# Four graph layers: the third layer's natural scores as an even stream, its row of maxima in the context bank, eight exponential buffers

**Profile.** How to read it: one execution, slowest core, us unless ns; L and a number is a source line. 1 busy time by engine, 2 the same in 40 slices (tenths; PEclk the granted TensorE clock), 3 DMA queues, 4 the chain that set the end, 5 groups by cost and what they waited for, 6 DMA issues and landing times.

```text
span 3642.7 us, 53154 instructions
## 1 busy us (share of the span) xinstructions
PE 2619.6 (72%) x16733; PEld 1240.9 (34%) x16837; DVE 2418.4 (66%) x6917; ACT 1664.0 (46%) x1869; POOL 793.6 (22%) x642
## 2 busy tenths in 40 slices
PE   3667965788757877569786697856967669667695
PEld 1242332423424234242333333333333333424334
DVE  4785567855677656776567765776656766578664
ACT  1453534644446444354443454544544536346352
POOL 1340024300243002330133301332014320143101
PEclk8877988889878898778897798977989779887797
DMA  2001000010000100001000010000000000000100
GB/s 70 7 1 36 1 7 6 1 36 1 7 6 1 36 1 7 6 6 31 1 7 6 11 26 1 7 6 17 20 1 7 7 21 15 1 7 1 28 9 6
DMA packets 47317, 43.19 MB, mean 12 GB/s; under 512 B 14576, under 2 KB 33648, under 8 KB 47024
## 3 DMA queue, kind: packets, MB, share of 16 engines
q1 hardware_dynamic: 47024, 39.57, 4.4%
HBM read 10.03 MB, written 4.19 MB: 4 GB/s over the span
## 4 chain that ended last, share of the span: by engine, by line
issue 55%; PE 18%; DVE 12%; POOL 10%; ACT 4%; POOLq 0%; DVEq 0%; ACTq 0%; another core or an unknown queue 0%
PE ps L1434 4%; DVE maps L908 2%; PE ps L1207 2%; PE ps L1179 2%; PE ps L1169 2%; PE ps L1160 2%; POOL rstd L384 2%; POOL bufd L414 1%; DVE maps L872 1%; PE ps L1271 1%; ACT maps L545 1%; PE ps L1221 1%; POOL arena L439 1%; POOL arena L436 1%; POOL arena L440 1%
## 5 line engine op out<-in xcount | busy, mean ns | idle before, releaser
L1003 DVE CUSTOM_DVE_ANT_0 junk<-ps,block_n 128x512 bf16<-128x512 f32 x1024 | 664.2, 686 | 368.9 <-issue 363.7
L578 ACT ACTIVATE maps<-ps 128x1024 f32<-128x1024 f32 x512 | 522.4, 1024 | 423.9 <-PE ps L1342 389.2
L532 ACT ACTIVATE parts<-maps,sd 128x1024 bf16<-128x1024 f32 x384 | 412.2, 1138 | 209.2 <-DVE maps L872 203.2
L1321 PE MATMUL ps<-arena 96*128 96x512 bf16 x1024 | 424.2, 417 | 109.5 <-DMA arena<-ones_b 78.7
L384 POOL TENSOR_TENSOR rstd<-mv,neg_half 128x4 f32<-128x4 f32 x96 | 95.7, 1011 | 1634.3 <-DVE mv L748 1634.3
L1340 PE MATMUL ps<-arena 97*128 97x512 bf16 x1024 | 398.4, 389 | 22.6 <-ACT arena L568 18.2
L908 DVE SCALAR_TENSOR_TENSOR maps<-ps,limit_t 128x1024 f32<-128x1024 f32 x256 | 301.6, 1220 | 89.0 <-PE ps L1207 87.8
L1342 PE MATMUL ps<-block_t,neg_ident_b 128*128 128x512 bf16 x920 | 355.3, 386 | 0.0
L545 ACT ACTIVATE maps<-maps 128x1024 f32<-128x1024 f32 x256 | 269.9, 1057 | 152.6 <-DVE maps L908 147.6
L1286 PE MATMUL ps<-arena,maps 128*128 128x102 bf16 x4096 | 254.3, 217 | 110.8 <-DVE maps L875 61.5
L872 DVE TENSOR_TENSOR maps<-parts,block_t 128x1024 bf16<-128x1024 bf16 x384 | 305.3, 853 | 15.7 <-ACT parts L532 8.9
(11 more groups left out here) (222 smaller groups left out, 3969.3 us busy)
## 6 DMA issues: line engine op xcount, KB each, us to landing
arena<-parts SPq DMA_DIRECT2D x768, 32.0 KB, 2.0
maps<-in_adj SPq DMA_DIRECT2D x1, 4096.0 KB, 12.9
xin<-in_x SPq DMA_DIRECT2D x8, 512.0 KB, 4.0
out_x<-xr SPq DMA_DIRECT2D x8, 512.0 KB, 3.2
wqkv<-in_L_gnn_w_qkv SPq DMA_DIRECT2D x1, 192.0 KB, 5.1
ffn<-in_L_gnn_w SPq DMA_DIRECT2D x2, 64.0 KB, 3.7
bufd<-in_L_gnn_a SPq DMA_DIRECT2D x1, 128.0 KB, 3.6
brow<-in_L_gnn_ln_g SPq DMA_DIRECT2D x2, 64.0 KB, 5.5
```

The lines of the kernel that those rows point to most:

```text
L532: sign_ready.by(act.activation(sign[:, k % 4, :], src, ACT.Sign, bias=sd[:, jt, nh + h:nh + h + 1]))
L578: p2_ready.by(act.activation(maps[:, n % 4, :].rearrange("p (a n) -> p a n", a=2), ps[:, 2 * (n % 2):2 * (n % 2) + 2, :], ACT.Exp))
L1003: nat_used.by(ve.tensor_tensor_reduce(junk[:, n % 3, :], ps[:, 6 + n % 2, :], block_n[:, it, half * HALF:(half + 1) * HALF], 1.0, -3.0e38, ...
L1321: nat_ps.by(pe.matmul(ps[:, 6 + n % 2, :], stq[0:K2, h, it * P:(it + 1) * P], stk[0:K2, h, half * HALF:(half + 1) * HALF], start=True, sto ...
```

**Starting point.**

- median of three runs: 3642.93 us (3641.87 to 3646.18)
- profiled execution, its own time: 3644.5 us
- its span: 3642.7 us
- TensorE busy, 16733 matmuls: 2619.6 us (72%)
- VectorE busy: 2418.4 us (66%)
- ScalarE busy: 1664.0 us (46%)
- GpSimd busy: 793.6 us (22%)
- mean granted TensorE clock: 0.846
- third layer, natural scores (L1321): 1024 matmuls
- third layer, exponentials (L578): 512 of 128 x 1024, 1024 ns each

**Task.**

```python
h = jnp.maximum(_layernorm(x, axis=-1), 0.0)
x = x + _L2_gnn_ref(h, adj, ...)
...
q, k, v = jnp.split(qkv, 3, axis=-1)
scores = jnp.einsum('fnhd,fmhd->fhnm', q, k) / jnp.sqrt(jnp.asarray(D, x.dtype))
mask = (adj > 0)[None, None, :, :]
scores = jnp.where(mask, scores, jnp.asarray(-1000000000.0, x.dtype))
attn = jax.nn.softmax(scores, axis=-1)
t = jnp.einsum('fhnm,fmhd->fnhd', attn, v).reshape(F, N, C)
x = _layernorm(x + t, ln1_g, ln1_b)
```

**Patch.** In the third layer, natural scores run 16 + 6 ahead of the tiles (`LEAD`), two for each tile through all heads. The row of maxima is transposed as bf16 into the bank that the next head's context will use, and ScalarE copies it after tile 5 instead of tile 6. Exponentials have eight buffers instead of four, and the value products follow one pair of tiles later; contexts move to other buffers. Rows without any neighbour keep their true maximum, so that a uniform average has to be added for them: eight matmuls with ones sum v2, ScalarE copies the sum, GpSimd spreads it (`lone2`), and VectorE adds it to each pair of heads. The first layer folds its clip bound into the weights and the exponential's scale, one mask table taking the place of `limit_t` and, in the second layer's comparison with signs, of `block_t`.

```diff
-AHEAD = [3, 3, 3, 3, 2, 2, 0, 0]
+LEAD = 6
...
# GpSimd
+                gp.wait_ge(csum2_out.sem, csum2_out.at(b, 1))
+                lone2_ready.by(gp.tensor_tensor(
+                    lone[:, :, :], empty[:, :].unsqueeze(2).broadcast_to([P, NT, H1 * F1]),
+                    csum[:, :].unsqueeze(1).broadcast_to([P, NT, H1 * F1]), ALU.mult))
...
# ScalarE
-                    p0_ready.by(act.activation(maps[:, n % 8, :], maps[:, n % 8, :], ACT.Exp))
+                    p0_ready.by(act.activation(maps[:, n % 8, :], maps[:, n % 8, :], ACT.Exp, scale=-CLIP))
...
+                act.wait_ge(csum2_ps.sem, csum2_ps.at(b, 1))
+                csum2_out.by(act.copy(csum[:, :].rearrange("p (h f) -> p h f", f=F1),
+                                      ps[:, 5, 0:H1 * 32].rearrange("p (h f) -> p h f", f=32)[:, :, 0:F1]))
...
-                        mrow_ready.by(act.copy(stq[K2:K2 + 1, h, :].rearrange("p (a n) -> p a n", a=2),
-                                               ps[K2:K2 + 1, 6:8, :]))
+                        mrow_ready.by(act.copy(stq[K2:K2 + 1, h, :], ps[K2:K2 + 1, 4 + h % 2, :].bitcast(BF16)))
...
-                        if n >= 4:
-                            act.wait_ge(pv2.sem, pv2.at(b, (n - 4) // 2 + 1))
-                        p2_ready.by(act.activation(maps[:, n % 4, :].rearrange("p (a n) -> p a n", a=2),
+                        if n >= 8:
+                            act.wait_ge(pv2.sem, pv2.at(b, (n - 8) // 2 + 1))
+                        p2_ready.by(act.activation(maps[:, n % 8, :].rearrange("p (a n) -> p a n", a=2),
                                                    ps[:, 2 * (n % 2):2 * (n % 2) + 2, :], ACT.Exp))
-                        if jt == 1 and h > 0:
+                        if jt == 4 and h > 0:
                             act.wait_ge(pv2.sem, pv2.at(b, NT // 2 * h))
-                            ctx2_out.by(act.copy(ctx2[:, h - 1, :], ps[:, 4 + (h - 1) % 2, :]))
-                        if jt == NT - 2 and h + 1 < H1:
+                            ctx2_out.by(act.copy(ctx2(h - 1), ps[:, 4 + (h - 1) % 2, :]))
+                        if jt == 5 and h + 1 < H1:
                             max_row(h + 1)
...
# VectorE, first layer (nlim_t is -2 * mask + 1; the weights carry -1 / CLIP)
-                            -CLIP, limit_t[:, c, half * HALF:(half + 1) * HALF].unsqueeze(1).broadcast_to([P, 2, HALF]),
-                            ALU.max, ALU.min))
+                            1.0, nlim_t[:, c, half * HALF:(half + 1) * HALF].unsqueeze(1).broadcast_to([P, 2, HALF]),
+                            ALU.min, ALU.max))
...
# VectorE, context(q)
-                    ctx2_nat.by(ins)
+                    reduced = mark(ins)
+                    if q == 0:
+                        ve.wait_ge(lone2_ready.sem, lone2_ready.at(b, 1))
+                    after(reduced)
+                    both = slice(2 * q, 2 * q + 2)
+                    ctx2_nat.by(ve.tensor_tensor(gsum[:, :, both, :], gsum[:, :, both, :],
+                                                 lone[:, :, :].rearrange("p t (h f) -> p t h f", f=F1)[:, :, both, :],
+                                                 ALU.add))
...
-                for h in range(H1):
-                    a = 0
-                    for jt in range(NT):
-                        if h + 1 < H1:
-                            for _ in range(AHEAD[jt]):
-                                row_max(h + 1, a)
-                                a += 1
-                            if AHEAD[jt] and a == 2 * NT:
-                                minus_max(h + 1)
+                for a in range(LEAD):
+                    row_max(1, a)
+                for n in range(H1 * NT):
+                    for k in (2 * NT + LEAD + 2 * n, 2 * NT + LEAD + 2 * n + 1):
+                        if k < H1 * 2 * NT:
+                            row_max(k // (2 * NT), k % (2 * NT))
+                            if k % (2 * NT) == 2 * NT - 1:
+                                minus_max(k // (2 * NT))
...
# TensorE, natural_scores
-                        if h:
-                            pe.wait_ge(mrow_ready.sem, mrow_ready.at(b, h))
...
# TensorE, max_row
+                    if h >= 2:
+                        pe.wait_ge(ctx2_out.sem, ctx2_out.at(b, h - 1))
+                    row = ps[K2:K2 + 1, 4 + h % 2, :].bitcast(BF16)
                     for it in range(NT):
-                        ins = pe.matmul(ps[K2:K2 + 1, 6 + it // 4, (it % 4) * P:(it % 4 + 1) * P],
-                                        mneg[:, h % 2, it:it + 1], ident_b[:, :], start=True, stop=True)
+                        ins = pe.transpose(row[:, it * P:(it + 1) * P], mneg[:, h % 2, it:it + 1], ident_b[:, :])
...
-                for a in range(2 * NT):
-                    natural_scores(0, a)
-                max_row(0)
-                scores2(0, 0)
-                scores2(0, 1)
...
+                def natural_next(k):
+                    if k < H1 * 2 * NT:
+                        natural_scores(k // (2 * NT), k % (2 * NT))
+
+                for k in range(2 * NT + 2):
+                    natural_next(k)
+                    if k == 2:
+                        for t in range(NT):
+                            ins = pe.matmul(ps[:, 5, 0:H1 * 32], ones[:, 0:P], v2[:, t, :, :].rearrange("p h f -> p (h f)"),
+                                            start=(t == 0), stop=(t == NT - 1))
+                        csum2_ps.by(ins)
+                max_row(0)
+                for k in range(2 * NT + 2, 2 * NT + 4):
+                    natural_next(k)
+                scores2(0, 0)
+                scores2(0, 1)
+                for k in range(2 * NT + 4, 2 * NT + LEAD):
+                    natural_next(k)
+                for n in range(H1 * NT):
+                    h, jt = n // NT, n % NT
+                    for half in range(2):
+                        natural_next(2 * NT + LEAD + 2 * n + half)
+                        if n + 1 < H1 * NT:
+                            scores2(n + 1, half)
+                    if jt % 2 and n >= 3:
+                        values2((n - 3) // 2)
+                    if h == H1 - 1 and jt % 2 and jt < NT - 1:
+                        turn_context(jt // 2)
+                    if jt == 5 and h + 1 < H1:
+                        max_row(h + 1)
+                values2(H1 * NT // 2 - 1)
```

More of the change, by code:

```diff
@@ L93, in program @@
         mask_t = sb("mask_t", [P, NT, N], BF16)
-        limit_t = sb("limit_t", [P, NT, N], BF16)
+        nlim_t = sb("nlim_t", [P, NT, N], BF16)
         block_t = sb("block_t", [P, NT, N], BF16)
@@ L159, in program, with ctx2 @@
             "p (u n) -> p u n", u=2)
-        ctx2 = maps[:, 4:8, :].rearrange("p t (s n) -> p (t s) n", n=HALF)
+        late2 = parts[:, :, :, :].rearrange("p a b n -> p (a b n)").bitcast(F32).rearrange("p (s n) -> p s n", n=HALF)
+        def ctx2(h):
+            if h >= 5:
+                return late2[:, h - 5, :]
+            return (hT, hT, flat(bufd[:, :, :]), flat(bufd[:, :, :]), flat(bufc[:, :, :]))[h][
+                :, (h % 2) * HALF:(h % 2 + 1) * HALF]
         sign = parts[:, :, :, :].rearrange("p a b n -> p (a b) n")[:, 0:4, :]
@@ L232, in program @@
         csum_out = signal("csum_out", 2)
+        csum2_ps = signal("csum2_ps", 1)
+        csum2_out = signal("csum2_out", 1)
+        lone2_ready = signal("lone2_ready", 1)
         g_ps = signal("g_ps", NT)
@@ L575, in batch @@
                         act.wait_ge(s2_ready.sem, s2_ready.at(b, n + 1))
-                        if n >= 4:
-                            act.wait_ge(pv2.sem, pv2.at(b, (n - 4) // 2 + 1))
-                        p2_ready.by(act.activation(maps[:, n % 4, :].rearrange("p (a n) -> p a n", a=2),
+                        if n >= 8:
+                            act.wait_ge(pv2.sem, pv2.at(b, (n - 8) // 2 + 1))
+                        p2_ready.by(act.activation(maps[:, n % 8, :].rearrange("p (a n) -> p a n", a=2),
                                                    ps[:, 2 * (n % 2):2 * (n % 2) + 2, :], ACT.Exp))
-                        if jt == 1 and h > 0:
+                        if jt == 4 and h > 0:
                             act.wait_ge(pv2.sem, pv2.at(b, NT // 2 * h))
-                            ctx2_out.by(act.copy(ctx2[:, h - 1, :], ps[:, 4 + (h - 1) % 2, :]))
-                        if jt == NT - 2 and h + 1 < H1:
+                            ctx2_out.by(act.copy(ctx2(h - 1), ps[:, 4 + (h - 1) % 2, :]))
+                        if jt == 5 and h + 1 < H1:
                             max_row(h + 1)
                 act.wait_ge(pv2.sem, pv2.at(b, NT // 2 * H1))
-                ctx2_out.by(act.copy(ctx2[:, H1 - 1, :], ps[:, 4 + (H1 - 1) % 2, :]))
+                ctx2_out.by(act.copy(ctx2(H1 - 1), ps[:, 4 + (H1 - 1) % 2, :]))
                 turn_out(hT, 8 + H1, 4)
@@ L643, in _ @@
             seq(ve.tensor_scalar(empty[:, :], rden[:, 0:NT], 0.0, None, ALU.is_equal))
```

(45 more changed lines are left out.)

**Outcome.** About level: a run takes 0.48% more time than it did.

The change made the kernel 0.5% slower: 3661.62 us (median of five runs, 3659.95 to 3663.64) against 3643.07 us beside it, ratio 1.0048, 95% interval [1.0033, 1.0062]. The profiled span is 3659.8 us, 17.1 us longer than before.

The account below looks back on a forecast made before the run. TensorE was taken to bound the third layer. Per batch, -1.5 - 1.3 - 1 + 4.8 - 2 + 0.5 gave -0.5 us, up to -2.5; eight batches -4 to -20 us, likeliest 3630 us, range 3600 to 3653.

Parts of the forecast that it names:

- TensorE bounds a head: Third layer: a head repeats every 16.31 us with TensorE hardly idle; matmuls per head stay, only waits can go.
- the even stream: Third layer, each head: with the early row of maxima, it removes 0.81 us of TensorE's waits.
- ScalarE's earlier copy: Third layer, each head: row copied before tile 6's exponential, adding 0.6 to 0.7 us wait at the scores of tile 8.
- The sum costs 4.5 to 5 us an item: Natural scores of head 0: eight fp32 products of 256 columns over v2, 4.5 to 5 us with full clock reached inside.
- The warm clock: Behind the sum over v2: TensorE's raised clock returns some 2 us in the maxima and the first scores.
- Six early scores: Third layer: six scores issued early fill idle time and save 6 x 0.22 = 1.3 us a batch.
- The later value products: Third layer, last head: value products issued later save about 1 us a batch.
- The addition of the term: End of each batch in the third layer: the added isolated-row term costs 0.5 us.
- The slow side: Sum over v2 wholly at low clock, nothing coming back: +3 us a batch, 3667 us at worst; slower had chance 0.18.

**Why the prediction was wrong.**

The prediction gave 3630 us, slightly faster, in a range of 3600 to 3653. The kernel took 3661.62 us, slower than the 3643.07 us before.

The main cause is the sum over v2, eight fp32 products with 256 columns that the term for isolated rows needs, placed behind the third natural score of each batch item. It holds TensorE for 5.07 us in the mean while VectorE has nothing to reduce (3.88 us idle in the item looked at, where the sum took 4.57), and the first exponential comes 4.0 us later in each item, 32 us in all. The runs show it from three sides. Put alone into the kernel before, the sum took it to 3671.47 us from 3644.87. Moved ahead of the natural scores, into idle time of TensorE, it left the changed kernel at 3619.48 us, 0.7% faster than before. Without the sum and the term the changed kernel took 3622.04 us.

A second loss has another cause. The first head of each item is 1.24 us longer than before, because its scores run longer at TensorE's low clock: the granted clock over their first 10 us is 0.60 in the mean of eight items, against 0.78 before. This comes with the new order of the stream, not with the sum: it is 0.61 in the changed kernel without any sum, and 0.81 in the kernel before with the sum added. Why the new order keeps the clock low for longer is open.

Point by point:

- *TensorE bounds a head; the even stream removes 0.81 us of waits, and ScalarE's earlier copy puts back 0.6 to 0.7.* Right. Heads 1 to 5, counted from 0, went from 16.31 to 16.02 us, a gain of 0.29 where 0.1 to 0.3 was forecast; TensorE's first scores of the next head now wait 0.51 us for the exponential that stands behind the copy.
- *The sum costs 4.5 to 5 us an item.* Right but for a little: 5.07 us of TensorE in the mean, and 4.0 us later at the first exponential.
- *The warm clock returns some 2 us behind it, in the maxima and the first scores.* This is the step that failed. In the maxima 1.0 us of the sum's 5.07 came back or was hidden. In head 0 nothing did: it took 17.62 us with the sum and 17.47 without. The clock did rise during the sum (0.78 granted, then 1.00), but at 1216 us in the item looked at it was back at 0.50, in the middle of the natural scores, and the first 9.5 us of head 0's scores ran at 0.50; in the other items that stretch was 6 to 10 us, before the change 3 to 6. The natural scores leave TensorE pauses of 0.16 to 0.58 us for VectorE's maxima; their later part stands at 0.50 with the sum ahead of it or without. With the sum directly in front of head 0 instead, the clock was 1.00 there and head 0 2.6 us shorter: the return forecast was possible, but only from another place.
- *Six early scores save 1.3 us an item.* About half of it shows: head 6, in which only ten natural scores are left to issue, took 15.36 us, 0.66 less than the heads before it.
- *The later value products save about 1 us in the last head.* Right: 16.41 to 15.48 us.
- *The addition of the term costs 0.5 us at the end.* Right: the addition takes 0.44 us between the last reduction and the reciprocal.
- *Setup was left out of the sum.* It grew by 3.6 us, of which the mask in eight pieces is 1.85 us.

For the sum and the clock together the forecast had 4.8 - 2 = 2.8 us an item. The fill up to the first exponential and head 0 together grew by 5.27 us. These 2.5 us an item, 20 us for eight, are most of the 32 us between forecast and measured time; setup and the missing half of the early scores are some 9 more. The slow side had been priced at 3 us an item, 3667 us, for a sum wholly at the low clock with nothing given back. By the forecast's own terms (7.5 us for such a sum, no return) it is 4.2 us an item, or 3677 us, so that the measured time lies near 3667 is luck: the sum was not wholly at the low clock, and what failed was the return behind it.

The Trainium skill's page "TensorE: Matmul & The Clock Gate", section "Part 1: The HAM clock gate", says that "the default state is throttled, and activity releases the throttle". The trace agrees, with 0.50 after 9.9 us of idle TensorE and 1.00 in the dense scores from 1233 us on. It also shows two things that this sentence alone would not lead one to expect: natural scores with pauses of at most 0.58 us did not keep the clock released, and the first 9.5 us of head 0's scores, with TensorE busy for 9.13 of them, were still at 0.50.

**What to carry to other kernels.**

A small new computation should be placed by what waits for its engine, not by where its inputs are ready: here 6 us of TensorE delayed the first exponential by 0.2 us in front of the first natural score, and 5 us of it by 4 us behind the third. A gain from a risen clock should be counted only where dense work follows directly; in this kernel a stretch paced by another engine lost it again before it was of use. And the fill of a stage repeats with every batch item: the 4 us that the sum added to the fill of each item, with 1.2 us in head 0, outweighed 3.3 us of real gains in the other seven heads.

**What the hardware showed that was not expected.**

TensorE's clock fell from 1.00 to 0.50 with the engine busy for 2.57 of the 4.30 us before and never idle for longer than 0.58 us. It then stayed at 0.50 for 17 us, the last 9.5 of them the first scores of head 0. It happened with the sum behind the third natural score and also with the sum in front of all of them (1.00 to 0.50 at 1198.3 us, 5.7 us after the sum's end).
